# Extra matrix products on unused results in the output chain of the last pair of an attention and feed-forward block

### What is the reference?

```python
x = L0_attn_x
mod = (_silu(L0_c) @ L0_wmod).reshape(L0_c.shape[0], 6, 1, -1)
sa, ca, ga, sb, cb, gb = (mod[:, 0], mod[:, 1], mod[:, 2], mod[:, 3], mod[:, 4], mod[:, 5])
...
h = _layernorm(x, axis=-1) * (1 + ca) + sa
x = x + ga * _L0_attn_ref(h, L0_attn_Wq, L0_attn_Wk, L0_attn_Wv, L0_attn_proj_w, L0_attn_proj_b)
h = _layernorm(x, axis=-1) * (1 + cb) + sb
x = x + gb * _L0_ffn_ref(h, L0_ffn_w_gate, L0_ffn_w_up, L0_ffn_w_down)   # 256 -> 704 -> 256, 4-bit quantized
```

### What was edited?

`turn_over` is called ahead of steps of the output chain. It does something only for the last pair: TensorE waits until all exponentials are done, and then issues n products of 128x128 by 128x512 (float32r, operands from the projection weights) into `sT`, whose content nothing reads any more. For the last pair this makes 10 ahead of the first `trans_o`, 4 ahead of each `project_o`, 30 ahead of `trans_h2`, 3 ahead of each of the two gate parts, 10 ahead of the first `trans_hq` and 4 ahead of each `down`: 72 products in all. They stand in TensorE's program ahead of the step's own wait.

```diff
+            def turn_over(p, n):
+
+                if p.index() == PAIRS - 1:
+                    pe.wait_ge(exp_ok, 20 * PAIRS)
+                    for _ in range(n):
+                        mm(sT[:, 0, :], w_hi[:, 0, 0, 0:P], w_hi[:, 0, 0, 0:512], start=True, stop=True)
+
             def behind(p, s, now):
                 for i in due(now, "trans_o", s):
+                    turn_over(p, 10 if i == 0 else 0)
                     yield from trans_o(p, i)
                 for i in due(now, "proj_o", s):
+                    turn_over(p, 4)
                     yield from project_o(p, i)
                 for i in due(now, "trans_h2", s):
+                    turn_over(p, 30)
                     yield from trans_h2(p)
                 for i in due(now, "gate", s):
+                    turn_over(p, 3)
                     yield from gate_up(p, i, 0)
                 for i in due(now, "up", s):
                     yield from gate_up(p, i, 1)
                 for i in due(now, "trans_hq", s):
+                    turn_over(p, 10 if i == 0 else 0)
                     yield from trans_hq(p, i)
                 for i in due(now, "down", s):
+                    turn_over(p, 4)
                     yield from down(p, i)
```

### Where does the old version spend its time?

How to read it: one execution, slowest core, us unless ns; L and a number is a source line. 1 busy time by engine, 2 the same in 40 slices (tenths; PEclk the granted TensorE clock), 3 DMA queues, 4 the chain that set the end, 5 groups by cost and what they waited for, 6 DMA issues and landing times.

```text
span 1751.1 us, 31868 instructions
## 1 busy us (share of the span) xinstructions
PE 1681.9 (96%) x11394; PEld 1532.9 (88%) x11394; DVE 1384.1 (79%) x3385; ACT 722.8 (41%) x1430; POOL 228.2 (13%) x520
## 2 busy tenths in 40 slices
PE   6779999999999999999999999999999999999984
PEld 3668999999998999999999999899999999999883
DVE  6777787888878788887887888788788887878764
ACT  3324444444444444444444444444444444444420
POOL 1011111111111111111111111111111111111100
PEclk9769999999999999999999999999999999999996
DMA  7223322322232232223223322322332232233210
GB/s 179 64 58 79 77 58 73 82 69 72 70 76 73 70 82 72 63 69 83 64 70 91 79 59 67 78 63 74 82 79 59 79 82 67 62 79 82 59 31 21
DMA packets 188301, 126.80 MB, mean 72 GB/s; under 512 B 153064, under 2 KB 167400, under 8 KB 186096
## 3 DMA queue, kind: packets, MB, share of 16 engines
q1 hardware_dynamic: 188144, 124.78, 28.3%
HBM read 53.15 MB, written 37.77 MB: 52 GB/s over the span
## 4 chain that ended last, share of the span: by engine, by line
PE 91%; DVE 5%; issue 2%; DMA 1%; ACT 1%; SPq 0%; POOL 0%; POOLq 0%; DVEq 0%; ACTq 0%
PE po L1326 24%; PE sT L1306 9%; PE mx L1281 9%; PE sT L1304 9%; PE pF L1224 7%; PE pF L1226 6%; PE pF L1228 5%; PE pS L1224 5%; PE pS L1228 5%; PE pS L1226 5%; PE pS L1258 3%; PE pF L1346 2%; PE pF L1400 1%; DMA area<-v_scr 1%; PE mx L1288 1%
## 5 line engine op out<-in xcount | busy, mean ns | idle before, releaser
L1326 PEld LDWEIGHTS po<-area 128*128 128x128 f32 x4608 | 682.0, 193 | 29.2 <-DMA area<-v_scr 5.4
L1326 PE MATMUL po<-area 128*128 128x65 f32 x4608 | 668.3, 260 | 3.8 <-DMA area<-v_scr 3.7
L1009 DVE CUSTOM_DVE_ANT_0 mx<-mx,mask_b 128x128 f32<-128x128 f32 (+7 forms) x512 | 389.8, 767 | 118.3 <-PE mx L1281 109.1
L798 ACT ACTIVATE area<-sT 128x512 f32<-128x512 f32 (+1 forms) x640 | 346.7, 556 | 307.0 <-PE sT L1306 305.3
L1304 PE MATMUL sT<-q_st,k_st 128*128 128x512 f32 (+3 forms) x768 | 294.0, 383 | 1.5 <-issue 1.0
L1306 PE MATMUL sT<-q_mx,k_one 65*128 65x512 f32 (+3 forms) x768 | 287.6, 387 | 0.0
L1281 PE MATMUL mx<-k_st,q_st 128*128 128x512 f32 (+4 forms) x768 | 268.2, 388 | 11.3 <-DVE m_col L1009 10.9
L712 POOL TENSOR_SCALAR_AFFINE_SELECT area<-area 128x128 f32<-128x128 f32 (+1 forms) x384 | 140.8, 370 | 796.1 <-ACT area L798 795.4
L783 ACT COPY tok<-pS 128x512 f32<-128x512 f32 x188 | 111.0, 590 | 241.2 <-PE pS L1228 241.2
L1224 PE MATMUL pS<-w_hi,h_hi 128*128 128x512 f32 x376 | 156.9, 417 | 5.9 <-DVE w_lo L962 2.9
L1304 PEld LDWEIGHTS sT<-q_st,k_st 128*128 128x128 f32 x768 | 148.5, 193 | 13.4 <-issue 1.3
(11 more groups left out here) (158 smaller groups left out, 2692.1 us busy)
## 6 DMA issues: line engine op xcount, KB each, us to landing
k_st<-k_st SPq DMA_DIRECT2D x32, 512.0 KB, 4.1
q_mx<-q_st SPq DMA_DIRECT2D x64, 256.0 KB, 3.2
v_scr<-tok SPq DMA_DIRECT2D x64, 256.0 KB, 2.0
area<-v_scr SPq DMA_DIRECT2D x64, 256.0 KB, 3.5
o_scr<-o_pos SPq DMA_DIRECT2D x128, 128.0 KB, 2.4
area<-o_scr SPq DMA_DIRECT2D x32, 512.0 KB, 3.2
xs<-in_L_attn_x_dram SPq DMA_DIRECT2D x32, 128.0 KB, 2.0
xr<-in_L_attn_x_dram SPq DMA_DIRECT2D x32, 128.0 KB, 2.1
```

The lines of the kernel that those rows point to most:

```text
L798: a.activation(probs[:, k % SLOTS, 0:UCOLS[u]], sT[:, k % 2, 0:UCOLS[u]], ACT.Exp, scale=SCALE).then_inc(exp_ok, 1)
L1009: v.tensor_tensor_reduce(src, src, mask_b[:, (NT - 1 - t) * P:], 1.0, -3e38, ALU.add, ALU.max, accum_out=m_col[:, g, t:t + 1]).then_inc(mx ...
L1326: last = mm(po[:, t % 4, :], probs[:, k % SLOTS, o + P * i:o + P * (i + 1)], v_pos[:, p.par, g, kt, :], start=(u in (0, 3) and i == 0), st ...
```

### How long did it take before?

| | us |
|---|---|
| median of three runs | 1747.44 |
| profiled execution, its own time | 1752.85 |
| profiled execution, span | 1751.1 |
| TensorE busy in the span | 1681.9 (96%) |
| VectorE busy in the span | 1384.1 (79%) |
| last pair: first `trans_o` transpose starts | 1709.52 |
| last pair: `trans_h2` starts | 1726.73 |
| last pair: first gate product starts | 1728.41 |
| last pair: VectorE multiplies the first up part in | 1732.58 |
| last pair: first `trans_hq` starts | 1738.21 |
| last pair: last VectorE operation of the second quantization ends | 1743.22 |
| last pair: last VectorE operation ends | 1748.92 |

### What happened to the run time?

The edit hardly moved the run time (-0.36%).

The changed kernel took 1743.46 us (median of ten runs, 1739.3 to 1745.49) against 1747.91 us for the kernel before (ten runs, 1744.64 to 1752.75). The ratio is 0.9964, with a 95% interval of 0.9951 to 0.9976: 4.2 to 8.6 us less. The quotient of the two medians is 0.9975, 4.45 us less, near the upper end of that interval.

A forecast was written before the change was run, and what follows sets the result against it. The prediction took the last pair's output chain, TensorE and VectorE waiting in turn, as the bound at the end. Savings 0.4 + 1.3 + 0.25 + 1.8 + 0.35 + 1.05 = about 5.1 us gave 1742.4 us, between 1739.5 and 1746.5.

The forecast's parts named there:

- fitted them into the waits: Last pair's tail: at 0.23 us each, 30 products need 6.9 of 8.1 us, ten need 2.3 of 3.9; cost about nothing.
- The three ahead of the first gate part: Added products inside the gate products: they delay a part that VectorE takes up much later, so cost about nothing.
- the output transposes and the projection products: Last pair: first four output transposes fall from 1.15 to 0.75 us, twelve projection products with their transposes from 3.48 to 2.15.
- the h2 transposes: Last pair's output chain, behind the 8.1 us wait: these transposes lose about 0.25 us.
- the first gate and up parts: Behind the h2 transposes: from 4.17 to about 2.4 us, 1.8 in the sum; ScalarE and VectorE keep their 1 us.
- VectorE bounds the stretch: From the first gate and up parts to the second quantization's end VectorE bounds the chain; faster first down half gives nothing.
- I expect the full clock to hold: Last pair's tail: the 72 added products keep TensorE busy, so its granted clock stays full.
- the last transposes and the last down half: End of the chain: last three transposes lose 0.35 us, last down half falls from 2.63 to about 1.58 us.
- The prediction's way to a slower kernel: Clock drops despite the products: about 0.43 us each, gaps overrun by some 2, 5 and 0.5 us, near 1755; slower 0.05.
- a forecast of 5.1: Whole tail: the terms for transposes, projection, gate and up, and last down half sum to about 5.1 us saved.

### Why was the prediction right, and the step in it that was not?

The main cause of the gain is TensorE's granted clock in the tail of the program. There the last pair's output chain runs alone, TensorE and VectorE take turns, and in the kernel before TensorE waited up to 8.1 and 3.9 us at a time, and the first projection products, the first gate and up products and both halves of the down product ran at a granted clock of 0.5 (1.2 GHz). The 72 added products, whose results nothing reads, keep the array busy in these waits, and the real work behind them finds the clock at 1.0 (2.4 GHz), in all three traces of the changed kernel up to and through the first half of the down product, and in one of them to the end. With the same 72 instructions cut from 512 to 8 columns the ratio to the kernel before was 1.0004 (0.9992 to 1.0016), against 0.9964 (0.9951 to 0.9976) for the change; with only the 30 products ahead of the h2 transposes left out it was 0.9983 (0.9971 to 0.9995). The Trainium skill, TensorE: Matmul & The Clock Gate, section "What's actually happening", says the same of the mechanism: half rate is the idle state, and activity releases the throttle. The traces agree: the gate products ran at 0.50 behind the wait of 8.1 us and at 1.00 behind the filled one.

**The added products cost nothing, but for the last four, told of below.** The prediction fitted them into the waits at 0.23 us each: 6.9 us into the 8.1 us wait, 2.3 us into the 3.9 us wait. Measured: 30 products took 6.99 us and left 1.3 us of the wait, ten took 2.45 us and left 1.0 us. The three ahead of the first gate part, which it left out of its account, cost nothing either: 0.3 us of a wait of 1.0 us was left behind them. The Trainium skill, TensorE: Matmul & The Clock Gate, section "Wait — 56ns, not 53.3ns?", has 0.216 us between 512-column products at full clock; the trace has 0.23, and the trace decides.

**The terms of the sum.** For the output transposes and the projection products it had 1.7 us; measured was 1.77 us (9.16 to 7.39, from the first output transposes to VectorE's taking up the projection). For the h2 transposes 0.25 us; measured 0.24 (1.68 to 1.44, to the first gate product). For the first gate and up parts 1.8 us, with ScalarE and VectorE still needing their 1 us behind the gate; measured 1.69 (4.17 to 2.48). That VectorE bounds the stretch from there to the last hq transposes, so that nothing is gained in it, holds: 10.70 us before and 10.75 after.

**The step that failed: "I expect the full clock to hold".** The prediction had the last transposes and the last down half gain 0.35 and 1.05 us, 1.4 in sum. From the last hq transposes to VectorE's taking up the down product it is 4.76 us in the kernel before, and 4.01, 4.21 and 3.31 us in three traces of the changed kernel: a gain of 0.75, 0.55 and 1.45 us. In the first two, the clock fell to 0.5 just ahead of the last transposes, by 0.6 and 0.2 us. The four added products behind them then took 2.06 us in place of 1.17, and the down product, which stands behind them in TensorE's program, started 0.3 us after its input was ready. The prediction's way to a slower kernel was that the clock drops in spite of the products and they overrun their waits; this is the same mechanism, in small. In the third trace the clock held, and the term was as forecast. The program is the same in all three, so what was wrong was to treat the clock as given by the program alone. Why it fell in two and held in one stays open. The whole tail, from the last but one VectorE operation of the pair before the last to that of the last pair, took 40.90 us before and gained 4.35, 4.02 and 5.03 us in the three traces, against a forecast of 5.1.

**The size in the times.** The forecast was 1742.4 us and the measured median 1743.46; 0.47 us of the difference is the kernel before, which has 1747.91 us over ten runs and 1747.44 over the three that the forecast started from. The medians differ by 4.45 us, within the 4.0 to 5.0 us of the tail. The ratio puts the gain at 4.2 to 8.6 us; whether anything beyond the tail stands behind its upper part is not shown. Comparing two profiled spans would have given 12.9 us, of which 8.5 lie ahead of the change.

What stays open is whether more products can make the clock hold every time. A kernel with eight more, five ahead of the first down half and three ahead of the last hq transposes, in the stretch that VectorE bounds, took 3.33 and 3.35 us from the last hq transposes on in two traces. But in one of them the clock fell inside the gate products instead, which took 3.87 in place of 2.49 us, 1.4 us of loss. The ratio of this kernel to the one before was 0.9965 (0.9952 to 0.9979), no different from the change itself.

### What carries over to other kernels?

Where TensorE waits several microseconds for another engine in a serial chain and then works on the critical path, read the granted clock of the work behind the wait; if it is half, products that nothing reads can be worth their place, as long as they end inside the wait at full clock. Count only the work that TensorE bounds: behind a VectorE-bound stretch a faster product gives nothing. Leave some slack in the wait, since a drop of the clock slows the added products as well: four of them took 2.06 us in place of 1.17.

### What did the runs show of the hardware that was not expected?

- The same program can show the clock falling in one execution and holding in another. Three traces of the changed kernel had the drop 0.6 us ahead of the last hq transposes, 0.2 us ahead of them, and not at all before the last operation, with the same products and the same 0.89 us of idle time ahead of these transposes. The Trainium skill, TensorE: Matmul & The Clock Gate, section "What's actually happening", calls the activity window free-running and explains by this why the rise to the full clock comes at a different point from run to run. A fall whose point varies is in line with that, though no run here set that phase.
- With the 72 added products cut to 8 columns TensorE's longest wait shrank from 8.1 to 4.9 us by the profile, as 30 of them and their weight loads took some 3 us of it, but the clock fell ahead of the h2 transposes all the same and the first gate and up parts took 4.19 us, against 4.17 before and 2.48 with 512 columns. A shorter wait in the profile is not yet a clock that holds.
